# Two PE branches of a graph layer kernel with their arms exchanged

## The edit

In both branches the test is turned around and the arms exchanged. The general form now stands in the `If` arm and first in the program; the short form stands in the `Else` arm, directly before the products that follow. The computation is the same in both forms, and no other engine's program is edited.

```diff
             pe.wait_ge(A_ready, 1)
-            with pe.If(nwin < 2):
+            with pe.If(nwin > 1):
+                neighbours(True)
+            with pe.Else():
                 neighbours(False)
-            with pe.Else():
-                neighbours(True)
...
-            with pe.If(nwin < 2):
+            with pe.If(nwin > 1):
+                tiles(True)
+            with pe.Else():
                 tiles(False)
-            with pe.Else():
-                tiles(True)
```

## The computation

```python
def _sage_layer(h, edge_src, edge_dst, deg_inv, W_self, W_neigh, b):
    msg = h[edge_src]
    agg = jax.ops.segment_sum(msg, edge_dst, num_segments=h.shape[0])
    mean = agg * deg_inv[:, None]
    return h @ W_self + mean @ W_neigh + b
...
h = relu(_sage_layer(x, src, dst, deg_inv, W_self0, W_neigh0, b0))
out = _sage_layer(h, src, dst, deg_inv, W_self1, W_neigh1, b1)
x = _layernorm(x + out)
```

## Where the time went without the edit

| what | value |
|---|---|
| time, median of 3 runs | 635.45 us (635.18 to 637.02) |
| time of the profiled execution | 634.75 us |
| its span in the profile | 633.0 us |
| PE busy | 605.3 us, 96% of the span |
| DVE, ACT, POOL busy | 453.6, 307.1, 137.2 us |
| mean granted clock of PE | 0.996 of full speed |
| PE's share of the chain that ended last | 91% |

### One profiled run, no edit

The page is one execution under the profiler, slowest core; times in us unless marked ns, Lnnn a source line. Parts: engine busy times, 40 slices in busy tenths (PEclk is TensorE's granted clock), DMA queues, the critical chain, the costliest instruction groups (busy, mean ns, idle before and its releaser), DMA issues.

```text
span 633.0 us, 11870 instructions
## 1 busy us (share of the span) xinstructions
PE 605.3 (96%) x3288; PEld 312.1 (49%) x3288; DVE 453.6 (72%) x1188; ACT 307.1 (49%) x580; POOL 137.2 (22%) x353
## 2 busy tenths in 40 slices
PE   3779999999999999999999999999999999999995
PEld 2644445445556666555555444444444443444442
DVE  7899679985666666288888687763296698667754
ACT  5673845443444445138988464443223312265543
POOL 4002445543455555300000000000133331000000
PEclk9899999999999999999999999999999999999999
DMA  8706000000000000156441000000535632502112
GB/s 332 279 1 265 2 2 1 0 2 1 1 2 0 0 0 1 31 205 232 141 158 34 35 1 1 2 0 1 200 114 186 217 129 67 215 35 99 68 45 81
DMA packets 14992, 50.36 MB, mean 80 GB/s; under 512 B 2488, under 2 KB 2648, under 8 KB 14944
## 3 DMA queue, kind: packets, MB, share of 16 engines
q1 hardware_dynamic: 14832, 49.57, 21.9%
q10 hardware_dynamic: 112, 0.20, 0.1%
HBM read 40.45 MB, written 9.31 MB: 79 GB/s over the span
## 4 chain that ended last, share of the span: by engine, by line
PE 91%; DVE 3%; DMA 3%; SPq 1%; issue 1%; ACT 1%; DVEq 0%; ACTq 0%
PE ps L801 28%; PE ps L704 16%; PE ps L676 15%; PE ps L838 14%; PE ps L743 13%; PE ps L596 3%; DMA ws<-in_L_gnn_W_neigh 3%; DVE wn L334 2%; DVE xz L1258 1%; PE ps L757 1%; SPq L408 1%; PE ps L607 0%; PE ps L623 0%; ACT wn L896 0%; ACT xz L882 0%
## 5 line engine op out<-in xcount | busy, mean ns | idle before, releaser
L528 POOL TENSOR_TENSOR A<-A,scratch 128x70 int32 x320 | 103.2, 343 | 148.6 <-ACT scratch L868 145.0
L801 PE MATMUL ps<-xz,wn 128*128 128x512 f16 x600 | 131.8, 379 | 2.0 <-issue 2.0
L676 PE MATMUL ps<-wn,xz 128*128 128x512 f16 x480 | 112.9, 378 | 2.8 <-DVE wn L334 1.4
L704 PE MATMUL ps<-xz,ws 128*128 128x420 f16 (+1 forms) x576 | 113.1, 339 | 0.1
L868 ACT ACTIVATE scratch<-ps 128x280 uint16<-128x280 f32 x160 | 63.7, 403 | 95.2 <-PE ps L596 70.7
L1220 DVE TENSOR_SCALAR lohot<-iota_lo,table 125x128 f16<-125x128 f16 x320 | 85.5, 267 | 32.6 <-PE ps L596 32.2
L801 PEld LDWEIGHTS ps<-xz,wn 128*128 128x128 f16 x600 | 58.5, 98 | 73.2 <-issue 3.5
L1222 DVE TENSOR_SCALAR scratch<-iota_q,table 125x140 f16<-125x140 f16 x320 | 87.0, 272 | 0.1
L743 PE MATMUL ps<-A,zh 128*128 128x420 f16 (+1 forms) x480 | 84.7, 340 | 0.0
L838 PE MATMUL ps<-wn,A 128*128 128x512 f16 x200 | 75.8, 379 | 0.0
L838 PE MATMUL ps<-ws,A 128*128 128x512 f16 x200 | 75.8, 379 | 0.0
(11 more groups left out here) (209 smaller groups left out, 653.1 us busy)
## 6 DMA issues: line engine op xcount, KB each, us to landing
ws<-in_L_gnn_W_neigh SPq DMA_DIRECT2D x16, 512.0 KB, 4.4
zh<-in_x SPq DMA_DIRECT2D x9, 512.0 KB, 7.7
scratch<-in_x SPq DMA_DIRECT2D x9, 512.0 KB, 3.3
ws<-in_L_gnn_W_neigh SPq DMA_DIRECT2D x4, 1024.0 KB, 17.3
ws<-in_L_gnn_W_self SPq DMA_DIRECT2D x4, 1024.0 KB, 8.7
ws<-in_L_gnn_W_self SPq DMA_DIRECT2D x8, 512.0 KB, 3.7
wn<-in_L_gnn_W_self SPq DMA_DIRECT2D x8, 512.0 KB, 4.9
partial<-scratch SPq DMA_DIRECT2D x8, 512.0 KB, 2.6
```

Of the source, the lines that this page charges most:

```text
L528: pool.tensor_tensor(a, a, stage32[0:TP, r, k], ALU.add).then_inc(chunk_added[k], 1)
L676: ins = pe.matmul(ps[0:TP, 2 * r + half, :], lhs(a, k, t), w[:, k, b, half * HD:(half + 1) * HD], start=(k == 0 and a == 0 and b == 0), st ...
L704: ins = pe.matmul(ps[:, b, 0:CH[n]], ws[:, k, a, bass.ds(f * P, P)], xT[h][:, k, CO[n]:CO[n] + CH[n]], start=(k == 0 and a == 0 and h == 0 ...
L801: ins = pe.matmul(ps[:, b, :], slot[:, k, a, :], Tm[m][:, k, w, :], start=(m in (1, 2, 5) and k == 0 and a == 0 and w == 0), stop=(k == HK ...
```

## Timing with the edit

About level: a run takes 0.21% more time than it did.

The changed kernel takes 637.36 us (median of 22 runs, 634.89 to 638.88), the kernel before 635.88 us in the same runs (22 runs, 633.85 to 637.02). The ratio is 1.0021, with a 95% interval of 1.0013 to 1.0029: slower by about 1.3 us, with 0.8 to 1.8 us in the interval. The profiled execution took 637.55 us, a little over the median, with a span of 635.8 us.

The account below looks back on a forecast made before the run. The prediction took PE to bound the kernel, so its stalls count in full. Removing two exit jumps (-2.4 us) and adding two entry jumps (+2.1 us) gave -0.3 us, about 635.1 us, range 633.3 to 636.8 us.

Parts of the forecast that it names:

- TensorE bounds the kernel at both branches: From 257 us to the end, the chain of waits is nearly only PE's matmuls; no other engine ends a wait there.
- a stall of its instruction stream counts in full: At both branches, any idle time of PE waiting for instructions was to add its whole length to the kernel's time.
- What the change takes away: Jumps at the exits of both short forms: about 0.6 us at the first, 1.8 us at the second, about 2.4 us together.
- the price of the new jumps: At the entries to both short forms: 0.6 to 1.8 us each, 1.2 to 3.6 us together, most likely near 2.1 us.
- no reason for a cheaper landing: At both entries, jumps were expected to cost what the exits' jumps had, most likely near 2.1 us together.
- queued matmuls at both entries: PE's queued matmuls hide part of a fetch, as at the exits; covering both entries wholly would give 633.1 us.
- instructions that had not yet arrived: Read as the cause of the idle 0.44 us at 356.13 us and 1.53 us at 535.27 us, behind the exit jumps.
- the price of a jump: At the second exit, the 1.53 us gap was counted within the 1.8 us that the jump there cost.
- The row with six matmuls and then the gap: Behind the second exit: by starts, PE lost about 0.13 us before six matmuls and about 1.7 us behind them.

## Looking back

### Why the prediction was wrong

**That TensorE bounds the kernel at both branches held.** The forecast said that a stall of its instruction stream counts in full. With the first branch alone turned around the kernel took 638.86 us against 635.52 us, 2.8 us by the ratio. From start to start its trace lost 3.8 us at the entry, and less the 0.6 us given back at the exit that makes 3.2 us, within the interval of 1.7 to 3.9 us.

**What the change takes away was sized right.** The forecast put it at 0.6 us at the exit of `neighbours` and 1.8 us at the exit of `tiles`, 2.4 us in all. In the changed kernel no gap stands at either exit, and with the second branch alone turned around the kernel was faster by 1.7 us (ratio 0.9973). The 0.6 us of the first exit are read from the traces alone; no run isolates them, and its gap of 0.44 us was 0.52 to 0.89 us in other executions of the same code.

**The step that failed is the price of the new jumps.** The forecast carried the price of the two exits over to the two entries, 0.6 to 1.8 us each and near 2.1 us for both, because it saw "no reason for a cheaper landing" there. Neither entry falls in that band. The entry into `tiles` costs nothing: L801 runs on into L838 without a gap, at 452.12 us. The entry into `neighbours` shows 3.4 us of idle time (1.17 and 2.20 us in the changed kernel's trace). Reckoned from start to start, as the 2.4 us were, it costs 3.7 us at full clock, about twice the upper bound. The sum is -2.4 + 3.7 = +1.3 us, and 1.3 us were measured (ratio 1.0021, interval 1.0013 to 1.0029). The forecast of -0.3 us had both entries wrong, in opposite directions, and 637.36 us lie above its range of 633.3 to 636.8 us.

**The main cause of the slowdown** is the second gap at the entry into `neighbours`, 2.20 us after 18 matmuls, and two things make it together. Instructions come over the DMA in transfers of 16 KB, and the trace shows a first and a second one behind each such jump. PE has only 18 matmuls, about 3.2 us of work, before it stops; the author reads this as a landing near the end of the first block, and the gap did go when the landing was moved. And the fetch of the next block starts 5.8 us after the first, since SyncE's 2.6 MB of weight loads go out from 266.04 us on, as PE reaches this point; with those loads held back it started after 3.4 us. Taking away either is enough: with the loads held the gap fell to 0.01 us and the kernel took 635.11 us against 635.52 us (ratio 0.9990); with the landing moved 100 instructions on by matmuls in the arm that is not run, and the loads as they were, the gap was gone and it took 635.15 us (ratio 0.9996). Both intervals lie below that of the changed kernel. Without this gap the turned branches are a draw or a slight gain. How the loads hold up the fetch is open: the traces show only that it begins later.

**The first gap at that entry, 1.17 us,** is where the jump's own wait shows. The branch stands behind the wait for the cast of `A`, which ended at 263.55 us, and the matmuls queued by then ended at 266.01 us. The first matmul behind the jump began 3.6 us after the cast, so 2.46 us of work covered most of it. In three further kernels with this jump the distance from the end of the cast to the next matmul was 3.6 to 4.0 us and the gap 1.16 to 1.54 us. So the wait for `A` seems to be what left too little queued work here; the forecast counted on queued matmuls at both entries and had no term for it. At the entry into `tiles` no such wait stands directly before the branch, and the fetch, begun at 449.05 us, was covered by products still queued, and the first weight load behind the jump stands at 451.74 us. This reading is from the traces; no run moved the branch ahead of the wait.

**The exits had been two different cases.** The forecast read both as "instructions that had not yet arrived". That fits the fetches: the first weight load behind `neighbours` stands 2.5 us after the fetch of 354.05 us, and the matmul behind the 1.53 us stands 2.3 us after that of 534.45 us. But it took 1.53 us as the price of a jump. With the landing behind `tiles` moved by 100 instructions in the kernel before (50 matmuls and their weight loads, never run), the jump stayed, the 1.53 us went, and the kernel took 634.55 us against 635.96 us (ratio 0.9979). With its bulk loads held instead, the gap stayed at 1.01 us and the time did not move (636.05 us, ratio 1.0001). So about 1.5 us of the price belonged to where the jump landed, by the author's reading six matmuls before the end of a block. The row with six matmuls and then the gap pointed at that, had the number six been taken up: the stall came behind the landing. The runs show only that 100 instructions further on there was no second gap, here and at the entry into `neighbours`.

**The half clock is probably not in the median.** In the profiled run of the changed kernel a stretch at half the granted clock behind the gaps (0.50 from 274 to 276 us) added about 1.7 us. In the run with only the first branch turned around the same two gaps brought no drop. The mean granted clock of the timed executions has a median of 0.992 in the changed kernel, and of 0.993 and 0.991 in two sets of 30 and 23 runs of the kernel before, where one such stretch would lower it by 0.003 (1.72 of 636 us). The profile shows 2.8 us more span than before, the medians 1.3 to 1.5 us: the drop can be the difference. This is argued from sizes; no run separates the clock from the gaps.

### What to carry to other kernels

In this kernel the price of such a jump went with three things: the work queued when PE reached it (no gap at the entry into `tiles`, 1.17 us at that into `neighbours`), the place where it landed (1.53 us after six matmuls, no second gap with the landing 100 instructions on), and the bulk loads running when the second fetch was due (it began 5.8 us after the first with them, 3.4 us with them held). Look for a row of few instructions and then an "issue" gap, as the six and the 18 matmuls here: 50 matmuls in an arm that isn't run took each of the two gaps away (1.53 and 2.20 us). Price each jump where it stands, and don't carry a gap from one to another.

### What the runs showed of the hardware that was not expected

- A jump over the longer general arm (`tiles`) cost nothing, and one over the shorter arm (`neighbours`) 3.4 us.
- The two first fetches behind a jump stood 3.0 to 3.6 us apart where bulk data weren't yet moving as the second came due, and 5.3 to 5.8 us where they were. The later ones are the entry into `neighbours` in three kernels (5.8, 5.4 and 5.7 us) and the exit of `neighbours` in the kernel before with the landing moved and with its later loads held (5.5 and 5.3 us). In those two the 0.5 MB load of the bias had begun just before the second fetch came due, and the fetch began with that load's last packets (360.4 and 361.0 us); in the kernel before load and fetch began together. There the landing left enough work, and no second gap came of it. The 16 KB transfer itself was not longer beside the loads: 59.2% of 0.1 us on 16 engines is 0.95 us at 270.3 us, and 72.8% is 1.16 us at 264.5 us, where nothing else moved. What grew was the time until it began.
- Unused instructions made the kernel before faster: 50 matmuls never run gave 1.3 us.
- Behind two gaps of together 3.4 us the granted clock fell to 0.50 in one profiled execution, and behind two of together 3.5 us it stayed at 1.00 in another.
